# The K parts of the windowed and the quarter attention are stored to DRAM from ScalarE's queue instead of SyncE's

## The chip, the cores and the metric

The kernel runs as one program on the 8 cores of one Trainium2 chip. Each core owns one quarter of one sequence of the output and computes the earlier layers redundantly. The metric is the device time of the slowest core in microseconds (us), from its first to its last instruction plus what lies around that. Engines are named as the profile names them: PE is TensorE, DVE is VectorE, ACT is ScalarE, POOL is GpSimd, SP is SyncE, which here issues DMAs and waits. A granted clock of 1.00 is PE's level of 2.4 GHz, 0.50 is 1.2 GHz.

## What is computed

Six residual layers act on x of shape (2, 1024, 128). The change touches the attention of the last two:

```python
x = x + 0.5 * _L0_ffn_ref(_layernorm(x), ...)      # 8 experts, top 2
x = x + _L0_attn_ref(_layernorm(x), ...)           # causal, 16 heads, and a memory term
x = x + 0.5 * _L0_ffn_ref(_layernorm(x), ...)
x = x + 0.5 * _L1_ffn_ref(_layernorm(x), ...)      # full attention, then 8 experts and one shared
x = x + _L1_attn_ref(_layernorm(x), ...)           # attention in a window of 65 keys  <- "window"
x = x + 0.5 * _L1_ffn_ref(_layernorm(x), ...)      # full attention again, for this core's quarter  <- "quarter"

q, k, v = ...                                      # 16 heads of 8 channels each
scores = einsum('bqhd,bkhd->bhqk', q, k) / sqrt(8)
attn = softmax(scores); ctx = einsum('bhqk,bkhd->bqhd', attn, v)
```

## The kernel before, in words

Every engine runs its own hand-written program; semaphores join them. The order of the stages is `PLAN`: experts, causal attention, experts, full attention with experts, windowed attention, quarter attention with experts. A `Mode` holds the sizes of an attention stage. `window` and `quarter` have one batch, 8 jobs of two heads each, and `stored_from = 1`.

**Parts.** `project` computes Q and K in float32 and splits each into three bf16 parts (`Qp`, `Kp`, 128 channels by 3 parts by columns). ACT writes the first part out of PSUM (L1507), DVE the two others (L1871, L1874, L1875). After the last part of Q, and again after the last part of K, DVE raises `parts_ready` by one. K has 1088 columns (padded), Q has 1024 in `window` and 256 in `quarter`.

**Stacks.** PE wants for each head a stack of 48 rows (six products of the three parts by 8 channels), two heads in one tile `QS[k]`/`KS[k]`, with 4 such buffers. A stack is built in one of two ways:
- `copy` (L684): straight from `Qp` or `Kp`, 6 small DMAs of 24, 16 and 8 rows for the two heads of a job, per tensor.
- `load` (L701): from DRAM, one DMA of 48 rows per head and tensor, so 4 per job. That needs the parts of all heads in DRAM: `store` (L691) writes them there with 6 DMAs per tensor, 256 KB each for Q in `window` (64 KB in `quarter`) and 272 KB each for K.

The causal and the full stage only copy. In `window` and `quarter`, job 0 is copied and jobs 1 to 7 are loaded. SP, in `stacks`, does in this order: wait for the Q parts; copy Q of job 0; store Q; wait for the K parts; copy K of job 0; store K; wait for `stack_stored`, that is for all 12 stores to have landed; load jobs 1 and 2. It then follows the schedule: when the row maxima of a job are ready, it puts them as three more rows into `QS` (L733, 2 DMAs), and it refills buffers as they come free.

**What PE and DVE do with them.** For each job PE computes the scores once to find the row maxima (`max_part`: L1195 and the mask L1181 in `window`, L1201 in `quarter`; 4 units per job), DVE reduces each unit (L1945), and a DVE, POOL, PE, ACT and SP chain brings the maxima into `QS` (L1949, L911, L1323, L1564, L733). Then PE computes the transposed scores for real (L1216, L1223), ACT takes the exponential (L1554), and PE multiplies by V (L1241, L1258). PE asks for `stack_in[k]` at the first `max` unit of a job, and the `max` units run 1.4 jobs ahead of the scores: all four of job 0 and then, with no scores between, those of job 1, with the transpose of job 0's maxima among them.

ACT in these stages: `project` (L1507, in `quarter` also the V tiles, L1524), then `attention`, whose first instruction is the copy of job 0's row maxima (L1564).

Of the kernel before, what the change touches and what calls it, by code (L numbers as in the profile page):

```python
# [20 lines left out]
HEADS, DH = 16, DIM // 16  # L21
WIN = 32

PADDED = SEQ + 2 * WIN
# [23 lines left out]
STACK = 64  # L48
Q_GROUPS = [(0, 3), (0, 2), (0, 1)]
K_GROUPS = [(0, 1), (1, 1), (2, 1)]  # L50
GROUP_ROWS = [(0, 3), (3 * DH, 2), (5 * DH, 1)]
# [195 lines left out]
def build(nc, d, out):  # L247
# [4 lines left out]
    with ExitStack() as ctx:  # L252
# [329 lines left out]

        projection_items = []

        def parts_of(which, b, at, width):

            off = (WIN if which else 0) + at
            return [(Kp if which else Qp)[:, m, b, off:off + width] for m in range(PARTS)]
# [30 lines left out]
        def _(sp):  # L619
# [43 lines left out]

            def stacks(mode):

                def held(which, j):

                    b = 2 * j // HEADS
                    if which:
                        return Kp, K_GROUPS, K_PART, KS, k_dram, b, PADDED  # L670
                    return Qp, Q_GROUPS, Q_PART, QS, q_dram, 1 if mode.kind == "quarter" else b, mode.QW

                def copy(j, which):

                    k = j % BUFFERS
                    parts, groups, _, dst, _, src, w = held(which, j)
                    for hh in range(2):
                        at = (2 * j + hh) % HEADS * DH
                        for (part, count), (row, copies) in zip(groups, GROUP_ROWS):
                            into = dst[k][STACK * hh + row:STACK * hh + row + copies * DH, 0:w]  # L680
                            rows = parts[at:at + DH, part:part + count, src, 0:w]
                            if count < copies:
                                rows = rows.broadcast_to([DH, copies, w])
                            sp.dma_start(into, rows).then_inc(stack_in[k], 16)  # L684
                            n.loads[k] += 1

                def store(which):

                    parts, _, part_of, _, dst, src, w = held(which, 0)
                    for grp in range(6):  # L690
                        sp.dma_start(dst[:, DH * grp:DH * (grp + 1), 0:w], parts[:, part_of[grp], src, 0:w])\  # L691
                          .then_inc(stack_stored, 16)
                        n.stored += 16

                def load(j):

                    k = j % BUFFERS
                    for hh in range(2):
                        for which in range(2):
                            _, _, _, dst, src, _, w = held(which, j)  # L700
                            sp.dma_start(dst[k][STACK * hh:STACK * hh + ROWS, 0:w], src[(2 * j + hh) % HEADS, :, 0:w])\  # L701
                              .then_inc(stack_in[k], 16)
                            n.loads[k] += 1

                def fill(j):

                    if j < mode.stored_from:
                        for which in range(2):
                            copy(j, which)
                    else:  # L710
                        load(j)

                if not n.parts:
                    sp.wait_ge(set_up, 3)
                for which in range(2):

                    sp.wait_ge(parts_ready, n.parts + which + 1)
                    copy(0, which)
                    if mode.stored_from < mode.jobs:
                        store(which)  # L720
                if mode.stored_from < mode.jobs:
                    sp.wait_ge(stack_stored, n.stored)
                for j in range(1, BUFFERS - 1):
                    fill(j)
# [688 lines left out]
        def _(act):  # L1413
# [127 lines left out]
            def attention(mode):  # L1541
# [35 lines left out]
                n.p += H * mode.jobs  # L1577
                n.splits += mode.jobs

            def out_proj(mode):  # L1580

                for quad in quads(mode.out_tiles):
                    bank = s_take()
                    act.activation(AOT[:, quad[0] * P:(quad[-1] + 1) * P], bank[:, 0:len(quad) * P], ACT.Copy)\
                       .then_inc(s_free, 1)
                    act.wait_ge(s_free, n.s + 2)
                    act.sem_inc(aot_ready, 1)
# [5 lines left out]
            for kind, arg in PLAN:  # L1593
                if kind == "moe":
                    norm_turn(ALL)
                    gate(0, arg)
                    experts(0, arg)
                elif kind == "attn":
                    norm_turn(arg.normed, with_experts=True)
                    project(arg)  # L1600
                    attention(arg)
                    out_proj(arg)
                else:
                    norm_turn(arg.normed, VEC["ln1_g"], True, arg is FULL)
                    project(arg)
                    attention(arg)
                    out_proj(arg)
                    norm_turn(arg.out_tiles, VEC["ln2_g"])
                    gate(1, arg.out_tiles)
                    experts(1, arg.out_tiles)  # L1610
# [516 lines left out]
```

## Time and profile before

| | |
|---|---|
| three runs of the kernel | 1337.27 us median (1326.21, 1337.27, 1381.75) |
| profiled execution, device time | 1327.11 us |
| its span on the slowest core, core 4 | 1325.3 us |
| spans of the eight cores | 1313.9 to 1325.3 us |
| PE, DVE, ACT, POOL busy on core 4 | 85%, 55%, 47%, 12% of the span |
| 16 DMA engines, mean busy share | 14.5% |

The profiled execution lasts 1.8 us longer than its span. A row of the timeline gives the start in us from the start of the span, the time up to the end of the last of its instructions, the engine, the line, what is written and read, the count, and in brackets how long the engine had been idle and what it waited for. "SPq" rows are the DMA-issuing instructions of SP. The windowed attention lies from about 1091 to 1179 us on core 4, the quarter attention from about 1195 to 1279.

### The profile page before, as it was taken

How to read it: one execution, taken by the hardware profiler on the slowest of the kernel's cores; microseconds unless marked ns; L12 is line 12 of the kernel's file. 1: busy time of each engine (PE TensorE's matmuls, PEld its weight loads, DVE VectorE, ACT ScalarE, POOL GpSimd, SP SyncE). 2: the span in 40 equal slices, each digit the busy share in tenths (PEclk: the TensorE clock that was granted, in tenths of full speed). 3: DMA queues.
4: the chain of work that ended last, by engine and by line, in shares of the span. 5: the costliest groups of instructions: out<-in, count | busy, mean ns of one | idle time of the engine just before them, and what ended most of it. 6: DMA issues, size and time to landing. Idle time of an engine off the chain costs nothing.

```text
span 1325.3 us, 26549 instructions; the slowest of 8 cores (1313.9 to 1325.3 us)
## 1 busy us (share of the span) xinstructions
PE 1132.7 (85%) x11087; PEld 768.9 (58%) x11087; DVE 733.9 (55%) x1515; ACT 625.6 (47%) x861; POOL 159.9 (12%) x347
## 2 busy tenths in 40 slices
PE   4999999879799999979998489998799984963879
PEld 4999999634344445548996122222389972641448
DVE  7323222587787777736323788887243234744844
ACT  3434444446555555554443067777543430431663
POOL 4000000137541010030001100000000000101100
PEclk9999999878799999997999679999889997986879
DMA  5000000032121111000100311100011105203113
GB/s 148 17 17 24 17 14 4 3 39 29 22 27 25 20 25 27 2 26 26 47 25 9 37 19 21 16 12 2 25 40 41 33 9 135 67 3 86 42 42 108
DMA packets 46585, 44.01 MB, mean 33 GB/s; under 512 B 8865, under 2 KB 32514, under 8 KB 46466
## 3 DMA queue, kind: packets, MB, share of 16 engines
q1 hardware_dynamic: 46466, 42.32, 14.5%
q8 instruction: 88, 1.44, 0.4%
q14 instruction: 31, 0.25, 0.1%
HBM read 26.04 MB, written 5.44 MB: 24 GB/s over the span
## 4 chain that ended last, share of the span: by engine, by line
PE 65%; DVE 21%; ACT 4%; SPq 4%; DMA 3%; issue 3%; DVEq 0%; ACTq 0%
PE pO L1056 18%; PE banks L1043 15%; DVE negmax L1945 14%; PE pO L1258 8%; PE banks L1201 4%; PE banks L1223 4%; PE pO L1272 2%; PE banks L1181 2%; SPq L684 2%; PE pO L955 2%; DMA QS<-max_rows 1%; PE banks L1118 1%; DVE XN L1649 1%; PE banks L984 1%; ACT PT_more L1554 1%
## 5 line engine op out<-in xcount | busy, mean ns | idle before, releaser
L1945 DVE TENSOR_REDUCE negmax<-banks 128x2 f32<-128x1024 f32 (+4 forms) x384 | 397.2, 1064 | 124.4 <-PE banks L1201 67.2
L1479 ACT ACTIVATE hidden<-banks,bias 128x512 f32<-128x512 f32 (+1 forms) x300 | 190.0, 663 | 253.1 <-PE banks L1043 252.9
L1056 PEld LDWEIGHTS pO<-W,hidden 128*128 128x128 f32 x2256 | 263.2, 192 | 4.8
L1056 PE MATMUL pO<-W,hidden 128*128 128x128 f32 x2256 | 264.1, 275 | 0.0
L1789 DVE SCALAR_TENSOR_TENSOR X<-pO,coef,X 128x128 f32<-128x128 f32 x282 | 79.9, 344 | 318.9 <-PE pO L1056 318.8
L1043 PE MATMUL banks<-XS,W1S 128*128 128x512 f32 (+1 forms) x900 | 221.4, 397 | 2.7 <-ACT hidden L1479 1.8
L1554 ACT ACTIVATE XN<-banks 128x1024 f32<-128x1024 f32 x160 | 163.5, 1027 | 92.0 <-PE banks L1181 56.5
L1201 PE MATMUL banks<-KS,QS 48*128 48x512 bf16 x704 | 136.0, 397 | 58.1 <-DVE negmax L1945 25.4
L1043 PEld LDWEIGHTS banks<-XS,W1S 128*128 128x128 f32 x900 | 164.1, 197 | 34.6 <-issue 5.3
L1223 PE MATMUL banks<-QS,KS 51*128 51x512 bf16 (+3 forms) x768 | 123.7, 353 | 30.6 <-DVE negmax L1945 21.6
L1201 PEld LDWEIGHTS banks<-KS,QS 48*128 48x128 bf16 x704 | 33.7, 95 | 170.8 <-issue 101.0
L1554 ACT ACTIVATE PT<-banks 128x1024 f32<-128x1024 f32 x80 | 82.1, 1026 | 53.1 <-PE banks L1181 31.0
L1554 ACT ACTIVATE PT_more<-banks 128x1024 f32<-128x1024 f32 x80 | 82.1, 1026 | 48.7 <-PE banks L1181 30.0
L1258 PE MATMUL pO<-XN,VJ 128*32 128x256 f32 (+1 forms) x1472 | 103.1, 360 | 0.4 <-ACT XN L1554 0.3
L1181 PE MATMUL banks<-halves 64*128 64x128 bf16 (+3 forms) x1216 | 95.1, 237 | 0.0
L1223 PEld LDWEIGHTS banks<-QS,KS 51*128 51x128 bf16 x768 | 33.0, 96 | 87.1 <-DVE negmax L1945 42.7
L1181 PEld LDWEIGHTS banks<-halves 64*128 64x128 bf16 x1216 | 60.3, 101 | 24.2 <-issue 5.6
L1564 ACT ACTIVATE max_rows<-banks 48x128 bf16<-48x128 bf16 (+1 forms) x40 | 10.6, 265 | 102.5 <-PE banks L1323 102.5
L955 PE MATMUL pO<-const,XN 128*128 128x128 f32 x84 | 21.9, 418 | 42.3 <-DVE XN L1649 19.7
L824 POOL TENSOR_TENSOR X<-X,out_bias 128x2048 f32<-128x2048 f32 (+1 forms) x2 | 6.8, 3425 | 402.3 <-DVE XN L1649 402.3
L1258 PE MATMUL pO<-PT_more,VJ 128*32 128x256 f32 (+1 forms) x736 | 52.8, 366 | 0.0
L1258 PE MATMUL pO<-PT,VJ 128*32 128x256 f32 (+1 forms) x736 | 52.1, 363 | 0.0
(232 smaller groups left out, 1017.5 us busy)
## 6 DMA issues: line engine op xcount, KB each, us to landing
W<-in_L_ffn_W_dram SPq DMA_DIRECT2D x64, 256.0 KB, 2.9
k_stack_dram<-Kp SPq DMA_DIRECT2D x12, 272.0 KB, 3.7
KS<-k_stack_dram SPq DMA_DIRECT2D x28, 102.0 KB
KS<-Kp SPq DMA_DIRECT2D x52, 51.0 KB
QS<-Qp SPq DMA_DIRECT2D x50, 48.0 KB
KS<-Kp SPq DMA_DIRECT2D x52, 34.0 KB
QS<-Qp SPq DMA_DIRECT2D x50, 32.0 KB
q_stack_dram<-Qp SPq DMA_DIRECT2D x6, 256.0 KB, 3.3
```

The lines of the kernel that those rows point to most:

```text
L684: sp.dma_start(into, rows).then_inc(stack_in[k], 16)
L955: ins = pe.transpose(bank[:, q * P:(q + 1) * P], a, ident)
L1043: ins = pe.matmul(pU[c][:, 0:w], W1S[k][wp][:, c * P:(c + 1) * P], XS[xp][:, blk, 0:w], start=(m == 0), stop=(m == 2))
L1056: ins = pe.matmul(y[:, r * P:(r + 1) * P], hidden[u % 2][:, c, r * P:(r + 1) * P], W2[k][:, c, :], start=(c == 0), stop=(c == FC - 1))
L1181: ins = pe.matmul(o[m], selected(hh, m), mask, start=False, stop=(m == 1), skip_group_check=True)
L1201: ins = pe.matmul(o[:, 0:w], Q[:, t * P:(t + 1) * P], K[:, WIN + at:WIN + at + w], start=True, stop=not last, skip_group_check=True)
L1223: ins = pe.matmul(o[:, x:x + count * P], K[:, WIN + kt * P:WIN + (kt + 1) * P], Q[:, q * P:(q + count) * P], start=(x == 0), stop=not caus ...
L1258: ins = pe.matmul(o, w, tiles, start=(c == 0 and m == 0), stop=(c == mode.H - 1), skip_group_check=True)
L1479: act.activation(hidden[u % 2][:, c, 0:w], pU[c][:, 0:w], ACT.Gelu, bias=bias1[k][:, c:c + 1]).then_inc(gelu_done, 1)
L1554: act.activation(PT[at % PT_RING], pair.rearrange("p h f -> p (h f)"), ACT.Exp, scale=SCALE).then_inc(exp_done, 1)
L1789: ins = dve.scalar_tensor_tensor(X[:, t, :], pO[u % 2][:, r * P:(r + 1) * P], coef[:, e, t:t + 1], X[:, t, :], ALU.mult, ALU.add)
L1945: dve.tensor_reduce(dst, src, AX_X, ALU.max, negate=True).then_inc(a_free, 1)
```

## The change

`copy`, `store` and `held` move out of SP's program, and take the queue as an argument, so that another engine can call them. SP no longer stores K: its loop over Q and K becomes wait, copy Q, store Q; wait, copy K; wait for the stores. ACT gets `key_stacks`, which runs after `project` and ahead of `attention` in each attention stage: where the mode stores at all, it waits for the K parts and issues the 6 stores of K. The 12 increments of `stack_stored` for which SP waits are the same; 6 of them now come from stores of ACT's queue.

```diff
@@ -582,6 +582,32 @@
+        def copy(queue, mode, j, which):
+            ...
+                    queue.dma_start(into, rows).then_inc(stack_in[k], 16)
+
+        def store(queue, mode, which):
+
+            parts, _, part_of, _, dst, src, w = held(mode, which, 0)
+            for grp in range(6):
+                queue.dma_start(dst[:, DH * grp:DH * (grp + 1), 0:w], parts[:, part_of[grp], src, 0:w]).then_inc(stack_stored, 16)
...
@@ -663,62 +689,39 @@
                 if not n.parts:
                     sp.wait_ge(set_up, 3)
-                for which in range(2):
-
-                    sp.wait_ge(parts_ready, n.parts + which + 1)
-                    copy(0, which)
-                    if mode.stored_from < mode.jobs:
-                        store(which)
+                sp.wait_ge(parts_ready, n.parts + 1)
+                copy(sp, mode, 0, 0)
                 if mode.stored_from < mode.jobs:
+                    store(sp, mode, 0)
+
+                sp.wait_ge(parts_ready, n.parts + 2)
+                copy(sp, mode, 0, 1)
+                n.loads[0] += 2 * 2 * len(GROUP_ROWS)
+                if mode.stored_from < mode.jobs:
+                    n.stored += 2 * 6 * 16
+
                     sp.wait_ge(stack_stored, n.stored)
@@ -1577,6 +1580,14 @@
+            def key_stacks(mode):
+
+                if mode.stored_from < mode.jobs:
+
+                    act.wait_ge(parts_ready, n.parts + 2)
+                    store(act, mode, 1)
+                n.parts += 2 * mode.batches
+
@@ -1598,11 +1609,13 @@
                 elif kind == "attn":
                     norm_turn(arg.normed, with_experts=True)
                     project(arg)
+                    key_stacks(arg)
                     attention(arg)
...
                     norm_turn(arg.normed, VEC["ln1_g"], True, arg is FULL)
                     project(arg)
+                    key_stacks(arg)
                     attention(arg)
```

On SP, in the windowed stage, the instructions from the end of the Q stores to the first stored stacks stood like this before (L691 is `store`, L684 `copy`, L701 `load`):

```order
L691 DMA q_stack_dram<-Qp 16x8x1024 x6
L684 DMA KS<-Kp 24x1x1088
L684 DMA KS<-Kp 16x1x1088
L684 DMA KS<-Kp 8x1088
L684 DMA KS<-Kp 24x1x1088
L684 DMA KS<-Kp 16x1x1088
L684 DMA KS<-Kp 8x1088
L691 DMA k_stack_dram<-Kp 16x8x1088 x6
L701 DMA QS<-q_stack_dram 48x1024
L701 DMA KS<-k_stack_dram 48x1088
```

and now they stand like this (L602 is `store`, L596 `copy`, L698 `load`):

```order
L602 DMA q_stack_dram<-Qp 16x8x1024 x6
L596 DMA KS<-Kp 24x1x1088
L596 DMA KS<-Kp 16x1x1088
L596 DMA KS<-Kp 8x1088
L596 DMA KS<-Kp 24x1x1088
L596 DMA KS<-Kp 16x1x1088
L596 DMA KS<-Kp 8x1088
L698 DMA QS<-q_stack_dram 48x1024
L698 DMA KS<-k_stack_dram 48x1088
```

Only the row of 6 K stores has gone; the quarter stage differs in the same way. On ACT, the end of `project` and the start of `attention` in the windowed stage stood like this:

```order
L1507 ACTIVATE Qp<-banks,vec 128x512 x2
L1507 ACTIVATE Kp<-banks,vec 128x512 x2
L1564 ACTIVATE max_rows<-banks 48x128
L1554 ACT_TABLE_LOAD
L1554 ACTIVATE PT<-banks 128x1024
```

and now:

```order
L1510 ACTIVATE Qp<-banks,vec 128x512 x2
L1510 ACTIVATE Kp<-banks,vec 128x512 x2
L602 DMA k_stack_dram<-Kp 16x8x1088 x6
L1567 ACTIVATE max_rows<-banks 48x128
L1557 ACT_TABLE_LOAD
L1557 ACTIVATE PT<-banks 128x1024
```

The 6 stores stand between the last K activation and the copy of job 0's row maxima. In the quarter stage they stand between the V tiles and that copy.

## Rows read from the trace of the kernel before

**Rows 1.** The page: span, chain shares by engine, the DMA queue.

```profile
span 1325.3 us, 26549 instructions; the slowest of 8 cores (1313.9 to 1325.3 us)
PE 65%; DVE 21%; ACT 4%; SPq 4%; DMA 3%; issue 3%; DVEq 0%; ACTq 0%
q1 hardware_dynamic: 46466, 42.32, 14.5%
```

**Rows 2.** Timeline of SP, windowed stage: start, length, line, what.

```profile
1098.14 4.41 SPq L684 DMA_DIRECT2D QS<-Qp  x6
1102.59 3.88 SPq L691 DMA_DIRECT2D q_stack_dram<-Qp  x6
1106.51 5.36 SPq L684 DMA_DIRECT2D KS<-Kp  x6
1111.91 4.26 SPq L691 DMA_DIRECT2D k_stack_dram<-Kp  x6
1119.54 0.35 SPq L701 DMA_DIRECT2D QS<-q_stack_dram  x1
```

**Rows 3.** The chain that ended last, windowed stage: start, length, what.

```profile
1106.51 0.87 SPq L684
...
1107.42 1.60 SPq L684
...
1115.20 4.33 DMA k_stack_dram<-Kp
...
1120.88 2.86 DMA KS<-k_stack_dram
```

**Rows 4.** Timeline of DVE, windowed stage.

```profile
1101.49 0.69 DVE L1875 TENSOR_TENSOR Kp<-rest,Kp 128x512 bf16<-128x512 f32 x1
...
1115.08 3.76 DVE L1945 TENSOR_REDUCE negmax<-banks 128x4 f32<-128x768 f32 x4 [7.91 <-PE banks L1181]
...
1124.97 1.92 DVE L1945 TENSOR_REDUCE negmax<-banks 128x4 f32<-128x768 f32 x2 [5.92 <-PE banks L1181]
```

**Rows 5.** Timeline of PE, windowed stage.

```profile
1113.82 0.51 PE L1195 MATMUL banks<-KS,QS 48*128 48x192 bf16 x4 [7.89 <-DMA KS<-Kp]
...
1123.78 0.50 PE L1195 MATMUL banks<-KS,QS 48*128 48x192 bf16 x4 [5.94 <-DMA KS<-k_stack_dram]
```

**Rows 6.** Stretches of the windowed stage: busy time by engine, granted clock, DMA share, GB/s.

```profile
1105.00:1106.00 1.00, 0.93 (x9) 0.74 (x7) 0.72 (x2) 0.00 (x0) 0.00 (x0) 1.00 1.03 352
...
1109.00:1110.00 1.00, 0.00 (x0) 0.00 (x0) 0.00 (x0) 0.00 (x0) 0.00 (x0) 0.50 0.52 133
```

**Rows 7.** The same in stretches of 2 us, while the K stores move.

```profile
1114.00:1116.00 2.00, 2.00 (x20) 1.42 (x18) 0.92 (x2) 0.00 (x0) 0.00 (x0) 0.50 0.97 333
1116.00:1118.00 2.00, 1.85 (x16) 0.86 (x11) 2.00 (x4) 0.00 (x0) 0.00 (x0) 0.50 0.98 297
```

**Rows 8.** Timeline of ACT: the first work of `attention` in both stages.

```profile
1126.15 0.27 ACT L1564 ACTIVATE max_rows<-banks 48x128 bf16<-48x128 bf16 x1 [27.38 <-PE banks L1323]
...
1224.21 0.27 ACT L1564 ACTIVATE max_rows<-banks 12x128 bf16<-12x128 bf16 x1 [21.30 <-PE banks L1323]
```

**Rows 9.** Timeline of SP, quarter stage.

```profile
1203.70 3.77 SPq L691 DMA_DIRECT2D q_stack_dram<-Qp  x6
1207.52 4.38 SPq L684 DMA_DIRECT2D KS<-Kp  x6
1211.94 4.30 SPq L691 DMA_DIRECT2D k_stack_dram<-Kp  x6
1219.37 0.32 SPq L701 DMA_DIRECT2D QS<-q_stack_dram  x1
```

**Rows 10.** Timeline of DVE, quarter stage.

```profile
1202.96 0.69 DVE L1875 TENSOR_TENSOR Kp<-rest,Kp 128x512 bf16<-128x512 f32 x1
...
1214.48 4.62 DVE L1945 TENSOR_REDUCE negmax<-banks 128x2 f32<-128x1024 f32 x4 [10.82 <-PE banks L1201]
...
1223.59 4.62 DVE L1945 TENSOR_REDUCE negmax<-banks 128x2 f32<-128x1024 f32 x4 [4.29 <-PE banks L1201]
```

More of the change, by code:

```diff
@@ L583, in build, with held @@
         projection_items = []
+        def copy(queue, mode, j, which):
+            k = j % BUFFERS
+            parts, groups, _, dst, _, src, w = held(mode, which, j)
+            for hh in range(2):
+                at = (2 * j + hh) % HEADS * DH
+                for (part, count), (row, copies) in zip(groups, GROUP_ROWS):
+                    into = dst[k][STACK * hh + row:STACK * hh + row + copies * DH, 0:w]
+                    rows = parts[at:at + DH, part:part + count, src, 0:w]
+                    if count < copies:
+                        rows = rows.broadcast_to([DH, copies, w])
+                    queue.dma_start(into, rows).then_inc(stack_in[k], 16)
[3 more added lines that the diff above has]
+                queue.dma_start(dst[:, DH * grp:DH * (grp + 1), 0:w], parts[:, part_of[grp], src, 0:w]).then_inc(stack_stored, 16)
+        def held(mode, which, j):
+            b = 2 * j // HEADS
+            if which:
+                return Kp, K_GROUPS, K_PART, KS, k_dram, b, PADDED
+            return Qp, Q_GROUPS, Q_PART, QS, q_dram, 1 if mode.kind == "quarter" else b, mode.QW
         def parts_of(which, b, at, width):
@@ L664, in stacks @@
             def stacks(mode):
[L666 to L693, printed above, removed]
                 def load(j):
@@ L699, in load @@
                         for which in range(2):
-                            _, _, _, dst, src, _, w = held(which, j)
+                            _, _, _, dst, src, _, w = held(mode, which, j)
                             sp.dma_start(dst[k][STACK * hh:STACK * hh + ROWS, 0:w], src[(2 * j + hh) % HEADS, :, 0:w])\
@@ L705, in fill @@
                 def fill(j):
+                    k = j % BUFFERS
                     if j < mode.stored_from:
                         for which in range(2):
-                            copy(j, which)
+                            copy(sp, mode, j, which)
+                        n.loads[k] += 2 * 2 * len(GROUP_ROWS)
                     else:
```

## The prediction, made before the changed kernel was run

> **What bounds the kernel now.** The page first: PE makes up 65% of the chain that ended last and DVE 21%; the queue of SP has 4% and DMA 3% [rows 1]. Those last two are small, and they are where the change works. Followed in order of time, the chain leaves PE and DVE in two places for long, at the start of the windowed and of the quarter attention. The timeline of SP shows why. In the windowed stage it issues, with hardly a gap, copies of Q, stores of Q, copies of K, stores of K from 1098.14 to 1116.17, and the first stored stack is loaded at 1119.54 [rows 2]. The chain walks through all of it: the last K store takes 4.33 us from issue to landing, then the loads of job 1 are issued, and their landing takes 2.86 us, to 1123.74 [rows 3]. PE meanwhile has the copied job 0 from 1113.82 and finishes it; then it sits idle for 5.94 us until 1123.78 [rows 5]. DVE, which sets the pace of this part, is done with job 0 at 1118.84 (1115.08 + 3.76) and waits 5.92 us, to 1124.97 [rows 4]. The quarter stage repeats it: K stores from 1211.94 to 1216.24, first load at 1219.37 [rows 9], DVE idle for 4.29 us between job 0 and job 1 [rows 10]. So at most 5.9 + 4.3 = 10.2 us are to be had by making job 1 arrive earlier while job 0 arrives as it does now.
>
> **What is removed from SP.** Six K stores, 4.26 us of issuing in the windowed stage [rows 2] and 4.30 in the quarter stage [rows 9]. They stand behind the K copies, so job 0 does not come earlier by this; only the loads behind them do.
>
> **What is added to ACT.** One wait and the same six stores, per stage. The K parts are complete at 1101.49 + 0.69 = 1102.2 and at 1202.96 + 0.69 = 1203.65 [rows 4, 10], so ACT can begin at about 1102.3 and 1203.7, 9.6 and 8.2 us ahead of SP before. Behind the stores on ACT stands the copy of job 0's row maxima, and before it ACT was idle for 27.38 and 21.30 us [rows 8]; the stores are hidden there. No row shows what an issue costs on ACT, since all DMAs go through one queue, SP's [rows 1]. Its bounds: nothing, and, from the nearest rows, SP's K stores at 4.26/6 = 0.71 us each, which I take, as it is the same DMA. It would have to be far more to hurt: with the last landing 4.33 us after its issue and 4.2 us from the first load's issue to job 1's landing (1119.54 to 1123.74), job 1 is late only if five issues take over 1123.74 - 4.2 - 4.33 - 1102.3 = 12.9 us, 2.6 us each.
>
> **What the stores share.** This is the term that decides the size. While stores move, the 16 DMA engines are busy: share 1.03 at 352 GB/s in one microsecond of the Q stores [rows 6], 0.97 and 0.98 at 333 and 297 GB/s under the K stores, mean 315 [rows 7]. Now Q and K stores run at the same time. Together they are 6 x (256 + 272) KB = 3.24 MB, 10.3 us at 315 GB/s. The Q stores alone (1.57 MB, 5.0 us) ended at about 1109.4 (share 0.52 in the microsecond from 1109) [rows 6], so the moving began at about 1104.4, 1.8 us behind the first issue; both together end at 1104.4 + 10.3 = 1114.7. The K copies of job 0 stand behind the Q stores on SP, and before, the first two of them took 0.87 and 1.60 us to issue [rows 3], where the six of the quarter stage took 4.38, 0.73 each [rows 9]: SP is held up while a backlog of large stores drains. That backlog now drains more slowly. How the engines divide themselves is not in the trace, so I bound it.
> - Q served first: job 0 lands as before at 1113.82. The K stores land at 1114.7, job 1 is there 4.2 us later at 1118.9, DVE starts on it 1.2 us after that (1123.74 to 1124.97 before) at 1120.1 instead of 1124.97: 4.9 us gained.
> - K served first: SP is held until 1114.7, issues four more copies (4 x 0.70 = 2.8, to 1117.5), the last lands 1.95 us later (1111.87 to 1113.82 before) at 1119.5. Job 0 then takes its 5.0 us (1113.82 to 1118.84), and DVE starts on job 1 at 1124.6: 0.4 us gained. The loads, issued at 1117.5, are there by 1121.7 and cost nothing.
> I take the middle, 2.6 us, since both streams begin within 0.3 us of each other.
>
> The Trainium skill says in "DMA: Bandwidth & Descriptors", section on queues, rings and completion order, that each DMA engine takes turns between the queue rows it has work for, packet by packet. By that rule neither stream is served first, and the value would be between the two ends, as taken.
>
> **The quarter stage.** Q is a quarter as wide: 6 x 64 + 6 x 272 KB = 2.06 MB, 6.6 us. From 1203.7 + 1.8 = 1205.5 this ends at 1212.1, when SP has just issued the K copies (1211.90) [rows 9]. Job 1 would be there at 1212.1 + 4.2 = 1216.3, before DVE is done with job 0 at 1214.48 + 4.62 = 1219.1 [rows 10]. So the whole 4.3 us are gained if job 0 is not late. If all K stores went first, SP's Q stores would drain at 1212.1 and job 0 land at 1212.1 + 2.8 + 1.95 = 1216.8 instead of 1213.8, and 1.3 us are left. I take 3.7, near the upper end: SP issues its Q stores at 64 KB in 0.63 us (3.77/6) [rows 9], 104 GB/s, under half of 315, so hardly a backlog forms ahead of the copies.
>
> **What is late next.** With job 1 there, DVE goes straight on from job 0. The loads of job 2 are issued directly behind those of job 1, the chain of row maxima starts from DVE's end of job 0 and runs beside job 1, so nothing else appears before the stage's normal pace. PE's clock was at 0.50 while job 0 was computed [rows 7]; a shorter gap behind it can give some tenths, which I count as nothing.
>
> **The sum.** 2.6 + 3.7 = 6.3 us off the profiled execution's 1327.1: **1320.8 us**. That execution lies 10 us under the median of 1337.3 and 1 us above the fastest run, 1326.2. The first five stages are untouched, and each core has the same places.
>
> **Rivals.**
> - *Both in full.* The Q stores keep their pace and the K stores fill what is left: 4.9 + 4.3 = 9.2 us, 1317.9. For it: in the 8 us between 1102 and 1110 only the Q stores saturate the engines. Against it: the shares above are at 1.
> - *Issues take turns.* If ACT's and SP's issues go through one place, six more issues stand among the Q stores. The copies would end 6 x 0.64 = 3.8 us later on SP: the windowed job 0 lands at 1116.7 (SP's hold-up of 1.0 us being gone), DVE starts on job 1 at 1121.8, 3.2 gained; in the quarter stage it lands at 1217.6, and of 4.3 there are 0.5 left. 1323.4. With the K-served-first ends above (0.4 + 1.3) it is 1325.4. Nothing in the trace speaks for or against one place, as one queue alone was in use. The six K stores' issue time is 4.26 us beside a landing of 4.33 [rows 2, 3].
>   The Trainium skill, same page, section "Issuing engines are not separate DMA queues", says that issuing from several engines "will only save the time on the sequencer it takes to initiate the DMA, which is usually small relative to the DMA itself". By this rule the gain is at most the issue time taken off SP, 4.26 + 4.30 = 8.6 us, 1318.5; that this time is small, the trace does not bear out here.
> - *Nothing moves.* If ACT needed 2.6 us per issue, all stays at 1327.1.
> - *Slower.* The two streams disturb each other, so that together they move less than 315 GB/s, and job 0 is late by more than the gap. At the middle way, job 0 lands at 1119.5 - 2.2 = 1117.3, and DVE loses once it lands past 1119.9, that is once 3.24 MB need over 12.9 us: under 250 GB/s. At half the rate, 157 GB/s, draining takes 20.6 instead of 10.3 us, job 0 lands at 1127.6, and 7.7 us are lost; the quarter stage drains at 1218.6 and loses some 2 us: 1336.8. Against it: the Q stores reached 352 GB/s, no sign of a store that is slow by itself.
>
> **How the numbers follow.** The forecast (partial gain in the first place, nearly full in the second) 0.5; both in full 0.17; issues that take turns or K served first 0.18; nothing 0.05; slower 0.1. The likeliest one's own range, from the ends 1.7 and 9.2 us, is 1317.9 to 1325.4. Two undisturbed runs of the same kernel, 1326.2 and 1337.3, lie 11 us apart, more than the whole effect. So the range goes from 1312 to 1336: below the full gain by 6 us, above up to the slower rival. A change of 2%, 27 us, is about the least that a measurement of this kernel tells from no change, and no case reaches it: within 2% 0.94, faster by more 0.03, slower by more 0.03, both for what the runs scatter.
>
> **What would show it.** ACT rows with 6 stores from about 1102.3 and 1203.7 relative to K parts' end, 0.6 to 0.7 us each. Between SP's last K copy and first load almost no gap, where there were 7.6 us. K copies that take over 5.4 us to issue in the windowed stage and about 4.4 in the quarter stage. DVE's 5.92 and 4.29 us gaps ahead of job 1 gone or under 0.5, and its 7.91 us ahead of job 0 longer by 2 to 4. DMA share at 1 for about 10 us. It would be wrong if job 0 lands later by more than 5 us, if ACT's issues take several us, or if the time saved at job 1 comes back as a wait for job 0's maxima or for job 2.

## The result, and the profile after

| | before | after |
|---|---|---|
| median of 12 runs each, in turns | 1336.1 us | 1329.12 us (1320.8 to 1331.4) |
| ratio of after to before, 95% interval | | 0.9953 [0.9934, 0.9972] |
| profiled execution, device time | 1327.11 us | 1326.99 us |
| its span, slowest core | 1325.3 us | 1325.2 us |

The kernel became faster by 0.47%, some 6.3 us of 1336, with an interval of 3.7 to 8.8 us. In some executions of every kernel the cores of a die have a lower granted clock and take longer (of before's twelve here four, from 1381.75 to 1418.04 us): all medians in this document include them, the ratios and single times leave them out. A second set of 12 runs of the same kernel, on another occasion (below), gave 0.9975 [0.9948, 1.0003], 3.3 us; that interval just takes in no change. The forecast of 1320.8 us was counted from the profiled execution's 1327.1; 1329.12 us is 8.3 us above it and within the range, but it is a median, and the change has to be compared with the change: 6.3 us forecast, 6.3 and 3.3 us in the two sets, 2.6 to 3.8 in the traces (below). The two profiled executions take the same time, although the traces show that the changed places became shorter: the five stages ahead of them, which the change does not touch, vary by more than that. Over the eight cores, the windowed stage's first Q copy begins at a median of 1091.3 us in the trace of before and 1096.0 in that of after. So the places are compared from their own beginnings, and on all eight cores.

The page of the changed kernel: the DMA queues, which are now two (packets, MB, share of 16 engines), and the chain's shares.

```profile
q1 hardware_dynamic: 44738, 38.98, 13.8%
q10 hardware_dynamic: 1728, 3.34, 0.8%
...
PE 64%; DVE 21%; ACT 5%; SPq 4%; DMA 3%; issue 3%; POOL 0%; DVEq 0%; ACTq 0%
```

q10 is ACT's. Its 1728 packets and 3.34 MB (2 stages of 6 stores of 272 KB) are what q1 has lost against [rows 1]. SP's share of the chain is 4% as before: the K stores left it, and yet it did not shrink.

The timeline of SP on core 4, both stages; it answers to [rows 2, 9].

```profile
1097.29 4.41 SPq L596 DMA_DIRECT2D QS<-Qp  x6
1101.75 7.13 SPq L602 DMA_DIRECT2D q_stack_dram<-Qp  x6
1108.92 5.79 SPq L596 DMA_DIRECT2D KS<-Kp  x6
1114.75 0.44 SPq L698 DMA_DIRECT2D QS<-q_stack_dram  x1
...
1205.54 5.37 SPq L602 DMA_DIRECT2D q_stack_dram<-Qp  x6
1210.96 5.45 SPq L596 DMA_DIRECT2D KS<-Kp  x6
1216.45 0.44 SPq L698 DMA_DIRECT2D QS<-q_stack_dram  x1
```

The 4.26 us of K stores have gone, and the gap ahead of the first load with them: it follows the last K copy by 0.04 us, where there were 7.7. But the six Q stores, which nobody changed, take 7.13 us to issue instead of 3.88, and in the quarter stage 5.37 instead of 3.77; the K copies take 5.79 and 5.45 instead of 5.36 and 4.38.

The timeline of ACT, same core: its stores, and the first work behind them, as [rows 8].

```profile
1101.43 7.11 ACTq L602 DMA_DIRECT2D k_stack_dram<-Kp  x6
1123.34 0.27 ACT L1567 ACTIVATE max_rows<-banks 48x128 bf16<-48x128 bf16 x1 [25.41 <-PE banks L1326]
...
1205.64 5.33 ACTq L602 DMA_DIRECT2D k_stack_dram<-Kp  x6
```

The stores lie inside the idle time of ACT, which still ends with PE's transpose. They cost ACT nothing that anybody waits for. The six lengths in the windowed stage are 0.60, 0.64, 1.05, 1.55, 1.61 and 1.51 us.

The chain that ended last, through the same stretch (start, length, what); [rows 3] are its counterpart.

```profile
1101.75 0.60 SPq L602
...
1102.39 0.70 SPq L602
...
1103.13 1.46 SPq L602
...
1106.12 1.39 SPq L602
...
1108.92 1.38 SPq L596
...
1110.34 1.51 SPq L596
...
1111.89 0.65 SPq L596
...
1114.06 2.36 DMA KS<-Kp
```

Here one sees what took the time. The first two Q stores cost 0.60 and 0.70 us to issue, and then each costs 1.3 to 1.5 (two of the four such Q stores are shown), the first two K copies too, until at 1111.89 an issue is back at 0.65. ACT's first two stores, from 1101.43 to 1102.70, overlap SP's first two, from 1101.75 to 1103.09: four issues in 1.66 us, each at about its old length. So two issues of different queues can run side by side; the long ones come only when several stores are under way.

The stretches of the same kernel: length, busy time of PE, PEld, DVE, ACT and POOL, granted clock, DMA share, GB/s.

```profile
1104.00:1105.00 1.00, 0.41 (x4) 0.21 (x2) 0.80 (x3) 0.00 (x0) 0.00 (x0) 1.00 1.03 341
1107.00:1108.00 1.00, 0.00 (x0) 0.00 (x0) 0.00 (x0) 0.00 (x0) 0.00 (x0) 1.00 1.05 358
1111.00:1112.00 1.00, 0.00 (x0) 0.00 (x0) 0.00 (x0) 0.00 (x0) 0.00 (x0) 0.50 1.03 352
1112.00:1113.00 1.00, 0.00 (x0) 0.00 (x0) 0.00 (x0) 0.00 (x0) 0.00 (x0) 0.50 0.83 252
1113.00:1114.00 1.00, 0.00 (x0) 0.00 (x0) 0.00 (x0) 0.00 (x0) 0.00 (x0) 0.50 0.45 54
```

Over the eight stretches from 1104 to 1112 the rate is 340 GB/s in the mean (295 to 358) and the share 1.00 to 1.05. The engines are full until about 1112.7. SP's slow issues begin at 1103.1 and end at 1111.85, 0.8 us before that.

The timeline of DVE, both stages; it answers to [rows 4, 10].

```profile
1117.92 3.76 DVE L1958 TENSOR_REDUCE negmax<-banks 128x4 f32<-128x768 f32 x4 [12.27 <-PE banks L1184]
...
1121.81 1.81 DVE L1958 TENSOR_REDUCE negmax<-banks 128x4 f32<-128x768 f32 x2
...
1218.97 4.62 DVE L1958 TENSOR_REDUCE negmax<-banks 128x2 f32<-128x1024 f32 x4 [13.46 <-PE banks L1204]
1223.71 4.61 DVE L1958 TENSOR_REDUCE negmax<-banks 128x2 f32<-128x1024 f32 x4
```

DVE's 5.92 and 4.29 us ahead of job 1 are gone. The gap ahead of job 0 has grown from 7.91 to 12.27 and from 10.82 to 13.46. Most of what was gained at job 1 was paid at job 0.

Counted from the stage's first Q copy, median of the eight cores, in us (windowed stage | quarter stage):

| | SP's Q stores | K stores | K copies | first load issued | job 0: PE starts | job 1: DVE starts |
|---|---|---|---|---|---|---|
| before | 3.95 \| 3.74 | 4.32 \| 4.31 | 4.69 \| 4.38 | 20.54 \| 20.03 | 15.09 \| 14.56 | 25.83 \| 24.22 |
| after | 7.61 \| 5.36 | 6.98 \| 5.34 | 5.72 \| 5.50 | 17.87 \| 15.37 | 19.83 \| 17.25 | 24.87 \| 22.63 |

The first three columns are the times over which the six DMAs are issued; the last is the number that counts. It falls by 0.96 and 1.59 us, 2.55 together. From the first Q copy of the windowed stage to the end of the span, the mean of the eight cores falls from 226.85 to 223.08, 3.8 us; in these means the two places give 2.6, and 1.1 lie elsewhere, 0.46 between the windowed job 1 and the quarter stage's first Q copy and 0.67 behind the quarter stage's job 1. That 1.1 is not more than this mean scatters: the same kernel traced twice gave 221.17 and 222.97 (merged and merged_timed below), and act_alone, whose two places are as before, 227.94. The 3.8 us are at the lower end of the 3.7 to 8.8 us of the timing and beside the 3.3 of the second one.

### The profile page after: what moved, and what is told of

The parts are those of the page before. It is cut to its first block, busy times and chain, and to the rows that moved or that the text cites. A ratio compares the mean times of both kernels' runs of the same rounds, so it can differ in the third digit from the quotient of the medians.

```text
span 1325.2 us, 26549 instructions; the slowest of 8 cores (1310.6 to 1325.2 us)
## 1 busy us (share of the span) xinstructions
PE 1135.2 (86%) x11087; PEld 773.1 (58%) x11087; DVE 726.3 (55%) x1515; ACT 625.6 (47%) x861; POOL 159.3 (12%) x347
## 3 DMA queue, kind: packets, MB, share of 16 engines
q10 hardware_dynamic: 1728, 3.34, 0.8%
## 4 chain that ended last, share of the span: by engine, by line
PE 64%; DVE 21%; ACT 5%; SPq 4%; DMA 3%; issue 3%; POOL 0%; DVEq 0%; ACTq 0%
PE pO L1059 18%; PE banks L1046 15%; DVE negmax L1958 14%; PE pO L1261 7%; PE banks L1204 4%; PE banks L1226 4%; PE pO L1275 2%; SPq L596 2%; PE banks L1184 2%; DMA QS<-max_rows 2%; PE pO L958 2%; DVE XN L1662 1%; PE banks L987 1%; ACT PT_more L1557 1%; PE pO L1157 1%
```

## The experiments

Two theories, called B and A in the expectations. **Per byte** (B): the 16 DMA engines are full, and whoever issues a DMA, on either queue, is held until the engines have taken up what came before; the price depends on the bytes. **Per DMA** (A, the rival of the prediction in which issues take turns): both queues' issues go through one place, so each DMA of one queue costs the other an issue. Besides (C): is ACT simply a slower place to issue from?

The runs were made in three groups, each beside the kernel before; its median was 1328.9 us in the first (act_alone, k_split, merged, act_all), 1328.8 in the second (k_twice, act_behind_q, act_all_merged, merged_timed) and 1337.0 in the third (sp_load_all, load_all, after_again). A kernel's time is read against that of its own group. Six kernels have one usable time only, which says little, as two of before's can lie 8 us apart (1323.5 and 1331.4 in the first group); their verdict comes from the stage times, medians of the eight cores, which repeat to about 0.3 us.

### ACT's stores alone

ACT waits until SP has issued its K copies. What do six issues cost on ACT when nothing else is issued?

```diff
                 if mode.stored_from < mode.jobs:
+                    sp.sem_inc(copies_issued, 1)
...
                     act.wait_ge(parts_ready, n.parts + 2)
+                    act.wait_ge(copies_issued, n.g2)
                     store(act, mode, 1)
```

> ACT still stores K, but waits until SP has issued all copies of job 0, so that its six stores are issued alone. All times from the first Q copy. If the two queues hold each other up when both issue (theory A: issues take turns), ACT's six stores take 4.2 to 4.4 us as on SP before, the six Q stores 3.8 to 4.1 us, job 0's first matmul comes at 15.1 (window) and 14.6 us (quarter), DVE's first reduction of job 1 at 25.8 and 24.2, all as before the change. If ACT is simply slow at issuing (theory C), its stores take 7 us (window) and 5.3 us (quarter) here too, and job 1 comes 1 to 3 us later than before.

SP and ACT on core 4, windowed stage:

```profile
1093.91 3.84 SPq L603 DMA_DIRECT2D q_stack_dram<-Qp  x6
1097.80 4.78 SPq L597 DMA_DIRECT2D KS<-Kp  x6
...
1102.72 4.45 ACTq L603 DMA_DIRECT2D k_stack_dram<-Kp  x6
```

Medians: ACT's stores 4.38 | 4.27 us, SP's before 4.32 | 4.31. An issue costs the same on both. Q stores (3.96 | 3.74), first load (20.68 | 20.08) and job 1 (26.02 | 24.29) are as before, and so is the time, 1328.08 us in one run. So ACT is not a slower place, the extra time of after comes from the overlap, and the second queue by itself is worth nothing.

### More DMAs with the same bytes, and more bytes

In the first of two kernels each K store is split into two column halves: 12 DMAs on ACT, the same 1.6 MB.

```diff
-                queue.dma_start(dst[:, DH * grp:DH * (grp + 1), 0:w], parts[:, part_of[grp], src, 0:w]).then_inc(stack_stored, 16)
+                for at in (0, PADDED // 2) if which else (0,):
+                    stop = PADDED // 2 + at if which else w
+                    queue.dma_start(dst[:, DH * grp:DH * (grp + 1), at:stop], parts[:, part_of[grp], src, at:stop]).then_inc(stack_stored, 16)
```

> Each K store is cut into two halves of the columns: 12 K stores per stage instead of 6, the same bytes. Theory A (issues take turns, a price per DMA): ACT's 12 stores take about 13 us in the window stage, SP's six Q stores stay at 7.1 to 8.3 us, and SP's six K copies behind them, now beside ACT's second half, take 7 us or more instead of 5.0 to 6.0; job 0's first matmul comes at 21 us or later instead of 19.8. Theory B (the queues are held back because the DMA engines are full, a price per byte): ACT's stores end when they did (about 7 to 8 us in all), K copies and job 0 as in the changed kernel, 5.0 to 6.0 us and 19.8.

Core 4, windowed stage, SP and ACT:

```profile
1095.48 5.84 SPq L604 DMA_DIRECT2D q_stack_dram<-Qp  x6
1101.36 7.12 SPq L596 DMA_DIRECT2D KS<-Kp  x6
...
1095.16 13.38 ACTq L604 DMA_DIRECT2D k_stack_dram<-Kp  x12
```

Medians: ACT's twelve take 13.04 | 9.59 us, but SP's Q stores take 5.85 | 3.76, less than in after, and in the quarter stage no more than before. Job 0 starts at 19.85 | 16.39 (after: 19.83 | 17.25). Six more DMAs made it no later; a price per DMA in job 0's start falls. But the per-byte theory is not borne out whole: ACT's 13.04 us and the 7.04 us of SP's K copies (5.72 in after) in the windowed stage are what the per-DMA theory had expected, and ACT's stores did not end after 7 to 8 us. Job 1 is at 25.04 | 21.79, the time of one run 1324.67 us.

The second kernel stores every K part twice, the second time into a tensor that nobody reads: 12 DMAs on ACT again, but 3.3 MB.

```diff
-                queue.dma_start(dst[:, DH * grp:DH * (grp + 1), 0:w], parts[:, part_of[grp], src, 0:w]).then_inc(stack_stored, 16)
+                for to in (dst, k_again) if which else (dst,):
+                    queue.dma_start(to[:, DH * grp:DH * (grp + 1), 0:w], parts[:, part_of[grp], src, 0:w]).then_inc(stack_stored, 16)
```

> Every K store is made twice, the second time into another DRAM tensor that nobody reads: 12 K stores per stage as in k_split, but with twice its bytes (4.91 MB of stores in the window stage instead of 3.24). Theory B (queues are held while the DMA engines drain, a price per byte): at the 345 GB/s that the changed kernel showed, draining takes 4.8 us longer, ACT's stores take 12 us, and in the window stage job 0's first matmul comes at about 24.5 us after the first Q copy instead of 19.8 (k_split: 19.85); DVE's first reduction of job 1 at 29 to 30 instead of 24.9. Theory A (a price per DMA whatever its size): as k_split, job 0 at 19.9, job 1 at 25.0.

SP on core 5:

```profile
1103.27 8.20 SPq L604 DMA_DIRECT2D q_stack_dram<-Qp  x6
1111.52 10.54 SPq L597 DMA_DIRECT2D KS<-Kp  x6
```

Medians: job 0 at 24.86 | 21.71, 5.0 | 4.5 us later than in after. The added 1.67 MB take 4.8 us at 350 GB/s, about the rate of after. Same number of DMAs as in the kernel before this one, and of packets (3456 on ACT's queue in both, 1728 in after), and job 0 starts 5.0 | 5.3 us apart: the price in job 0's start goes by the bytes. It comes to SP as a hold on whatever it issues, here the small K copies (9.98 | 8.68 us for six, against 4.69 | 4.38 in before). Job 1 starts at 30.16 | 27.09, later than in before, and the one run took 1334.11 us against 1328.8.

### K stores behind SP's Q stores

If a backlog is what holds SP, does it help that ACT starts only when the Q stores are issued?

```diff
                     store(sp, mode, 0)
+                    sp.sem_inc(q_issued, 1)
...
                     act.wait_ge(parts_ready, n.parts + 2)
+                    act.wait_ge(q_issued, n.g2)
                     store(act, mode, 1)
```

> As the changed kernel, but ACT starts its K stores only when SP has issued its Q stores, so that they compete with SP's K copies and not with the Q stores. Theory B: the Q stores take 4 us again; K copies are then held beside the K stores, up to 1.4 us each, job 0's first matmul at 16 to 17 us (window) instead of 19.8; the K stores begin at 8.3 and are drained at about 15, so loads at 15.5 to 16.5 and DVE's first reduction of job 1 at 21 to 22 instead of 24.9. Quarter stage: Q stores 3.8, job 0 at 16 to 17, job 1's reduction at about 21.5 instead of 22.6. If only the Q stores and not the copies were held by the other queue, job 0 would land at 15.1 and 14.6 as before the change.

SP and ACT on core 4:

```profile
1100.34 3.92 SPq L603 DMA_DIRECT2D q_stack_dram<-Qp  x6
1104.38 8.23 SPq L597 DMA_DIRECT2D KS<-Kp  x6
...
1104.39 8.22 ACTq L603 DMA_DIRECT2D k_stack_dram<-Kp  x6
```

Missed: job 0 starts at 20.30 | 19.20, not earlier but later than in after, and job 1 at 25.71 | 24.58, hardly other than in before (25.83 | 24.22). The Q stores are back at 3.98 | 3.74 us, but the K copies, which now meet the K stores, take 8.37 | 7.83. SP's hold is moved from one group of instructions to the next. The stretches of this kernel on core 4 show something more:

```profile
1106.00:1108.00 2.00, 0.00 (x0) 0.00 (x0) 0.00 (x0) 0.00 (x0) 0.00 (x0) 0.50 1.04 324
1108.00:1110.00 2.00, 0.00 (x0) 0.00 (x0) 0.00 (x0) 0.00 (x0) 0.00 (x0) 0.50 0.84 245
1110.00:1112.00 2.00, 0.00 (x0) 0.00 (x0) 0.00 (x0) 0.00 (x0) 0.00 (x0) 0.50 0.65 147
1112.00:1114.00 2.00, 0.00 (x0) 0.00 (x0) 0.00 (x0) 0.00 (x0) 0.00 (x0) 0.50 0.80 213
```

The last of the Q stores issued from 1100.34 lands at 1107.90. From 1108 on copies of 8 to 24 rows and stores of 272 KB are issued side by side, and the engines fall to 147 to 245 GB/s with shares of 0.65 to 0.84. Each issuer takes 1.4 us per DMA in the mean (8.23/6 and 8.22/6), single stores between 0.60 and 2.03, though the mean share of the 16 engines is under 1. One store of 272 KB in 1.37 us is 203 GB/s, about the 202 that the three stretches from 1108 to 1114 have in the mean: here the rate is about what the issues feed. So a hold is not only a matter of full engines, unless some of the 16 are full while others are not, which a mean share can't tell. The kernel took 1330.39 us in one run.

### All stores on ACT

SP is left with the copies only.

```diff
                 copy(sp, mode, 0, 0)
-                if mode.stored_from < mode.jobs:
-                    store(sp, mode, 0)
...
+                    act.wait_ge(parts_ready, n.parts + 1)
+                    store(act, mode, 0)
                     act.wait_ge(parts_ready, n.parts + 2)
                     store(act, mode, 1)
```

> ACT stores Q too, as soon as the Q parts are there; SP only copies. Theory A: 12 copies and 12 stores share one place, 24 issues of 0.6 us = 14.4 us, job 0's first matmul at 15 to 16.5 us and job 1's first reduction at 21 to 24 us (window), so 2 to 4 us less than the changed kernel in each stage: ratio to before 0.992 to 0.997. Theory B: the copies are small and are not held up, job 0's first matmul at 10.9 us, job 1's first reduction at about 17 to 18 us in the window stage, 7 us less than the changed kernel, ratio to before about 0.988.

SP and ACT on core 0:

```profile
1090.39 7.29 SPq L596 DMA_DIRECT2D QS<-Qp  x6
1097.72 7.88 SPq L596 DMA_DIRECT2D KS<-Kp  x6
...
1090.39 6.15 ACTq L602 DMA_DIRECT2D q_stack_dram<-Qp  x6
1096.58 9.00 ACTq L602 DMA_DIRECT2D k_stack_dram<-Kp  x6
```

Neither theory's numbers. In the windowed stage both groups of copies are held (7.29 and 7.88 us for six; 4.41 for Q in after; only the first two Q copies still take 0.78 and 0.72), as every copy now stands beside a store, and job 0 starts at 19.03. In the quarter stage, where the Q stores are small, the K copies take 4.78 us and job 0 starts at 11.99, 5.3 us earlier than in after. Job 1 is at 24.71 | 21.06. The time: 1324.27 us, 0.9963 [0.9938, 0.9988], as good as the change, not measurably better.

### Fewer, larger stores

The rows of the stack in DRAM are ordered by channel first, so that the six stores per tensor become three, of three, two and one of the six products. For Q they carry the parts one to three, one to two and one; for K one part each, which the DMA writes three, two times and once. Same bytes; all else as in after.

```diff
-            for grp in range(6):
-                queue.dma_start(dst[:, DH * grp:DH * (grp + 1), 0:w], parts[:, part_of[grp], src, 0:w]).then_inc(stack_stored, 16)
+            by_channel = dst.rearrange("h (d g) w -> (h d) g w", g=6)
+            for (part, count), (row, copies) in zip(K_GROUPS if which else Q_GROUPS, GROUP_ROWS):
+                rows = parts[:, part:part + count, src, 0:w]
+                if count < copies:
+                    rows = rows.broadcast_to([P, copies, w])
+                queue.dma_start(by_channel[:, row // DH:row // DH + copies, 0:w], rows).then_inc(stack_stored, 16)
```

> Both the Q and the K stores are merged to 3 DMAs each, which write the same rows and bytes (the rows of a stack in another order in DRAM, for Q and K alike). Theory A with a price per DMA: 6 issues of 0.6 us, so the Q stores take 3.6 us instead of 7.1 to 8.3, job 0's first matmul comes at 14.5 to 15.5 us (window) instead of 19.8, and DVE's first reduction of job 1 at 21 to 22 instead of 24.9. Theory A with a price per row of the DMA, or theory B (price per byte): the Q stores take 7 us or more in all, job 0 at 19 to 20, job 1 at about 24.9 as in the changed kernel.

SP and ACT on core 4:

```profile
1097.27 2.21 SPq L606 DMA_DIRECT2D q_stack_dram<-Qp  x3
1099.52 9.28 SPq L596 DMA_DIRECT2D KS<-Kp  x6
...
1096.90 2.39 ACTq L606 DMA_DIRECT2D k_stack_dram<-Kp  x3
```

All large stores are issued by 1099.5, and then six copies of a few rows take 9.28 us, while the engines move what was issued (354 to 381 GB/s in the stretches up to 1107, 69 behind). This is the backlog without any large DMA being issued beside it. Both theories missed here. The per-byte one had the Q stores at 7 us or more and job 0 at 19 to 20: they take 2.60 | 2.08, so what holds an issue is not the bytes ahead of it alone. On core 1 the sixth store was issued 7.46 us after the first Q copy, with none of the 3.24 MB landed (the first lands at 8.55), where after on core 4 needed 11.58 us for twelve smaller ones. The per-DMA one had job 0 at 14.5 to 15.5: it starts at 17.82 | 15.62, 2.0 | 1.6 us earlier than in after but later than that, as the copies pay for the drain, with nothing issued on ACT. Job 1: 22.88 | 21.00. The profiled execution took 1321.08 us. Timed once more, as merged_timed:

> The same kernel as merged, now timed in rounds: by the trace its two gaps are 6.2 us shorter than before the change (2.95 window, 3.2 quarter), 3.6 us shorter than in the changed kernel. Expected 5 to 7 us under the kernel before, ratio 0.994 to 0.997. A ratio at 1 would mean that what the trace shows at the start of a stage is given back later in it.

The stage times repeat (job 1 at 23.01 | 20.99), and the time is 1322.88 us, 0.9943 [0.9923, 0.9963].

With merged stores and all of them on ACT, both edits together:

> ACT makes all stores of both stages, merged to 3 DMAs per tensor; SP only copies. From merged (378 GB/s while stores move) the 3.24 MB of the window stage drain in 8.6 us; ACT's first store can start 0.7 us after the first Q copy, so they are drained at 10.5 to 12 instead of 14.3. Theory B: SP's K copies are let go then, job 0's first matmul at 13 to 15 us, job 1's loads at 12 to 15, DVE's first reduction of job 1 at 18.5 to 21 us (window) against 25.8 before, 24.9 changed, 22.9 merged; quarter stage 18.5 to 20 against 24.2, 22.6 and 21.0. Time 8 to 12 us under the kernel before, ratio 0.991 to 0.994. If, as in act_all, single issues of ACT are held for 2.6 us when copies mix with stores, job 1 comes no earlier than in merged, ratio about 0.995.

Job 0 at 16.59 | 14.65, job 1 at 21.69 | 20.03, in the windowed stage later than the 13 to 15 and 18.5 to 21 that I expected; 1319.83 us, 0.9936 [0.9916, 0.9956].

### No copies, and one queue again

If the small copies are what pays, let job 0 be loaded like the others. In the kernel with the label load_all SP stores Q, ACT stores K (merged), and SP loads job 0 when all stores have landed. In sp_load_all SP stores K too, so the change itself is undone.

```diff
-        self.stored_from = 1 if kind in ("window", "quarter") else self.jobs
+        self.stored_from = 0 if kind in ("window", "quarter") else self.jobs
...
                 sp.wait_ge(parts_ready, n.parts + 1)
-                copy(sp, mode, 0, 0)
-                if mode.stored_from < mode.jobs:
+                if mode.stored_from:
+                    copy(sp, mode, 0, 0)
+                else:
                     store(sp, mode, 0)
...
                     sp.wait_ge(stack_stored, n.stored)
+                    load(0)
```

> As sp_load_all, but ACT stores K. Theory B: the same as sp_load_all within 0.5 us in both stages, since K is stored when its parts are there in both, and one queue is free in time (Q is issued in 1.5 us, K is ready at 4.1). Theory A: job 1's first reduction 2 us or more earlier than in sp_load_all.

> No copies in the two stages: SP alone stores Q and K, merged to 3 DMAs per tensor, and job 0 is loaded from DRAM like the others; ACT issues nothing. If copies are what is held up and what slows the stores (theory B with mixing), the stores have the engines to themselves: Q issued at once and drained at 6 us, K issued from 4.1 us and drained at 10.4 (378 GB/s), first load at about 11.2, job 0's first matmul at 15 to 15.5, DVE's first reduction of job 1 at 20 to 21 us (window), against 25.8 before, 24.9 changed and 21.7 in act_all_merged; quarter stage 20 to 20.5 against 24.2, 22.6 and 20.0. Ratio to before 0.991 to 0.995, though one queue issues everything. If a second queue is what brings the gain (theory A), this is no better than the kernel before.

SP of sp_load_all on core 0, then PE and DVE:

```profile
1102.86 2.52 SPq L606 DMA_DIRECT2D q_stack_dram<-Qp  x3
1106.99 2.03 SPq L606 DMA_DIRECT2D k_stack_dram<-Kp  x3
1113.39 0.33 SPq L702 DMA_DIRECT2D QS<-q_stack_dram  x1
...
1117.75 0.51 PE L1206 MATMUL banks<-KS,QS 48*128 48x192 bf16 x4 [7.78 <-DMA KS<-k_stack_dram]
...
1119.01 3.76 DVE L1962 TENSOR_REDUCE negmax<-banks 128x4 f32<-128x768 f32 x4 [7.79 <-PE banks L1192]
...
1122.90 1.81 DVE L1962 TENSOR_REDUCE negmax<-banks 128x4 f32<-128x768 f32 x2
```

Counted from the first store here, as there is no copy: job 0 starts at 14.85 | 14.25 with one queue and at 14.85 | 14.26 with two, a little earlier than in before (15.09 | 14.56), although it now waits for every byte to reach DRAM and come back. Job 1 follows directly, at 19.99 | 19.63 with one queue and 20.00 | 19.64 with two. Against before that is 5.8 + 4.6 = 10.4 us; from the first store of the windowed stage to the end of the span the mean of the cores is 216.71, 10.1 less. The time of sp_load_all is 1329.33 us against 1337.01, 0.9932 [0.9909, 0.9956]; of load_all 1327.37 in one run. So without copies the second queue gives nothing, and one queue alone gives at least as much as the change. These kernels differ from before in two things, the merged stores and the missing copies, and no run has the one without the other on one queue.

### The change once more

The kernel of the change, not altered, beside the two above:

> The changed kernel again, unaltered, timed beside the other kernels of these experiments. By the trace its job 1 starts 1.0 us (window) and 1.6 us (quarter) earlier than before, and 3.8 us lie between the mean spans from the windowed stage's first Q copy to the end. If the earlier start is all, the ratio is 0.997 to 0.998; if the first measurement (0.9953) holds, 5 to 8 us come from somewhere that the start of the stages doesn't show.

1333.12 us against 1337.01, 0.9975 [0.9948, 1.0003]. Its stage times repeat the first run: Q stores 7.46 | 5.36, job 0 at 19.65 | 16.99, job 1 at 24.77 | 22.37; from the first Q copy to the end 223.39 (223.08). The stage times agree to a third of a microsecond on what the change does; the total doesn't tell 3 from 6.

## Why the prediction was right or wrong

- **The place and the kind of gain: right.** DVE's gaps ahead of job 1 vanished in both stages, the first load follows SP's last copy at once, and the gap ahead of job 0 grew by 4.36 (12.27 - 7.91) and 2.64 us, where I had said 2 to 4: the first is over it. The DMA engines were at share 1 from 1104 to 1112.7, some 9 us, where I had said 10.
- **"I take the middle, 2.6 us", windowed stage: wrong.** The gain is 0.96 us in the median of the cores (2.3 on core 4, where before had an unusually long wait). The end "K served first" had the mechanism and nearly the number: SP held until the drain ends, job 0 late, 0.4 gained. The trace shows SP's issues at 1.3 to 1.5 us until 1111.85. Nor does the hold begin where I put it, at the first two K copies: of the 3.68 us by which SP's issues grew on core 4, 3.25 (7.13 - 3.88) are on the Q stores ahead of them and 0.43 (5.79 - 5.36) on the K copies. I had bounded how the *engines* divide themselves and took the middle between two streams. But what counted is how *issues* are held: with ACT's stores under way SP's issues became longer too, and job 0's copies, issued behind the Q stores, came through only at the end of the drain. PE starts on job 0 4.74 us later (19.83 against 15.09). A fair division of the engines, which the middle stood for, does not prevent that.
- **"Hardly a backlog forms ahead of the copies", 3.7 us in the quarter stage: wrong.** 1.59 us (median; on core 4 24.35 - 22.62 = 1.73). I had looked at SP's stores alone, 64 KB in 0.63 us. ACT's six of 272 KB run beside them and fill the engines, and SP's Q stores took 5.37 us for 3.77, its K copies 5.45 for 4.38: 1.60 + 1.07 = 2.67, which is the 2.64 by which DVE's gap ahead of job 0 grew. The end that I gave for "all K stores first", 1.3, was the near one.
- **ACT's issues at 0.6 to 0.7 us each: right alone, wrong beside SP.** 4.38/6 = 0.73 in act_alone, 7.11/6 = 1.19 and 5.33/6 = 0.89 in after. ACT has 25 us of idle time for it, so the term cost nothing.
- **315 GB/s: low.** The stretches show 340 in the mean. With it the drain ended at 1112.7, where 1101.75 + 1.8 + 10.3 would be 1113.9; the size of the error is one microsecond, in the other direction than the two above.
- **The sum.** 2.6 + 3.7 = 6.3 was predicted; the trace has 0.96 + 1.59 = 2.55 from the two places, and 3.8 from the windowed stage's first Q copy to the end, of which 1.1 may be scatter. That the timing's first result also comes to 6.3 is luck and does not support the sum, as its interval reaches down to 3.7 and the second timing gave 3.3.
- **The rivals.** "Both in full" is out: nothing keeps its pace. "Issues take turns" had a time near to the traces' (3.7 us gained) with a wrong mechanism: the first four issues of after overlap, k_split and k_twice put the price on bytes, and in merged SP's copies are held with ACT issuing nothing. "Slower" had a true core: the rate can fall while both queues are in use, down to 147 GB/s in act_behind_q, but with stores beside stores it does not (340 GB/s).

The Trainium skill says in "DMA: Bandwidth & Descriptors", section "Issuing engines are not separate DMA queues", that DMAs issued by different engines run on the same 16 and interleave. This the trace bears out: from 1104 to 1108 on core 4 of after, 385 packets of q1 and 322 of q10 are moved. The saving of issue time of which the section speaks next (4.26 us here) was not had in full: SP was rid of 4.26 us of K stores and got 3.25 us (7.13 - 3.88) of it back on its own Q stores.

## What to carry to other kernels

When a burst of stores fills the DMA engines, moving part of it to a second queue gains little: here both queues' instructions were held, and the small urgent transfers behind them paid. Add up the bytes that are issued ahead of the first transfer that somebody waits for, and divide them by the full rate: in after (3.24 MB at 340 GB/s, 9.5 us) and in k_twice that is about when it could start. Then look for an order or a form without the small transfers in the burst: here one queue with 6 merged stores and no copies gained 10.4 us at the two places, where the second queue gained 2.6.

## What the runs showed of the hardware

- **The time of an issue instruction depends on the load.** The same six DMAs took 3.88 us beside nothing and 7.13 beside another queue's stores; six copies of 8 to 24 rows took 4.4 us alone and 9.28 while 3.2 MB drained (merged). An issue that is held costs 1.3 to 1.5 us instead of 0.60 to 0.73 in many cases: a store of 256 KB 1.33 to 1.46 (after), a copy behind merged stores 1.38 and 1.39 (in the chain of merged). It is not always so: single issues take up to 2.03 us in act_behind_q (core 4) and 2.73 in act_all (core 0).
- **Small copies issued beside large stores went with a lower rate**: 147 to 245 GB/s (act_behind_q), where the stores of after moved at 340 in the mean. Copies behind stores that were all issued did not (354 to 381 in merged).
- **Merged stores moved a little faster**: 380 GB/s in the Q stores of sp_load_all on core 0, where three DMAs carry what six did at 352 in before [rows 6], and 354 to 381 in merged. Their rows have another order in DRAM too, so the number of DMAs need not be the reason.

```profile
1104.00:1106.00 2.00, 1.18 (x10) 0.99 (x10) 1.90 (x4) 0.00 (x0) 0.00 (x0) 1.00 1.02 380
```

What stays open: what holds an issue, and for how long. Bytes set when job 0 gets through (k_split against k_twice), but the traces show neither the bytes nor the number of the DMAs under way to decide alone whether an issue is held. In after ACT's third store takes 1.05 us with four stores, 1.08 MB, issued ahead of it and none landed, while in merged (core 1) its second takes 0.60 with 1.62 MB ahead. In before SP's fifth store takes 0.60 us with four ahead, while in sp_load_all (core 5) the third takes 1.25 with two. Open too is whether the remaining 1.1 us of the traces' 3.8 are more than scatter.
